# The last residual addition done by accumulating transfers into the output instead of by GpSimd

**Profile.** How to read it: one execution, slowest core, us unless ns; L and a number is a source line. 1 busy time by engine, 2 the same in 40 slices (tenths; PEclk the granted TensorE clock), 3 DMA queues, 4 the chain that set the end, 5 groups by cost and what they waited for, 6 DMA issues and landing times. The chain is left out here.

```text
span 1290.8 us, 33329 instructions
## 1 busy us (share of the span) xinstructions
PE 1117.5 (87%) x11668; PEld 634.1 (49%) x11668; DVE 998.7 (77%) x2750; ACT 850.9 (66%) x1826; POOL 654.5 (51%) x672
## 2 busy tenths in 40 slices
PE   2879999999999996999999999489999999814884
PEld 1334444444444443566666666346566665402652
DVE  2769999999999993788898889449999998673223
ACT  0468888888888885556555655258999998523314
POOL 3113444455332410456565666538888887514663
PEclk9989999999999998899999999759999998655998
DMA  4231111111111110000000000013122111041117
GB/s 106 62 95 30 32 31 27 31 33 30 31 35 28 33 32 2 1 2 2 1 2 1 2 2 2 2 37 94 51 53 54 38 39 32 10 139 28 45 42 197
DMA packets 83124, 48.89 MB, mean 38 GB/s; under 512 B 17095, under 2 KB 80016, under 8 KB 82960
## 3 DMA queue, kind: packets, MB, share of 16 engines
q1 hardware_dynamic: 81168, 43.06, 12.4%
q0 software_dynamic: 1792, 3.70, 1.1%
HBM read 16.51 MB, written 10.26 MB: 21 GB/s over the span
## 5 line engine op out<-in xcount | busy, mean ns | idle before, releaser
L551 DVE TENSOR_REDUCE mxsS<-scoreS 128x2 f32<-128x512 f32 x512 | 329.0, 685 | 44.1 <-PE scoreS L657 39.4
L449 ACT ACTIVATE PTS<-stS 128x512 f32<-128x512 f32 x512 | 283.4, 591 | 58.3 <-PE stS L661 58.0
L1780 POOL TENSOR_TENSOR ghid<-gprod,ghid 128x512 f16<-128x512 f32 x144 | 165.4, 1159 | 125.1 <-ACT ghid L1882 123.5
L657 PE MATMUL scoreS<-QK 31*128 31x256 f16 x1024 | 170.7, 282 | 28.4 <-DVE mxsS L551 12.3
L856 POOL TENSOR_TENSOR PTP<-PTP,EP 128x512 f32<-128x512 f32 x128 | 162.8, 1283 | 59.7 <-ACT PTP L1028 59.6
L661 PE MATMUL stS<-QK 32*128 32x256 f16 x1024 | 167.0, 279 | 1.3 <-ACT PTS L449 1.3
L677 PE MATMUL pvS<-PTS,Vx 128*32 128x256 f32 x2048 | 140.5, 393 | 0.5 <-ACT PTS L449 0.4
L1180 DVE TENSOR_SCALAR AP<-score_psP 128x768 int32<-128x768 int32 x128 | 121.6, 950 | 20.9 <-PE score_psP L1309 20.1
L1882 ACT ACTIVATE ghid<-gprod 128x512 f16<-128x512 f32 x144 | 90.0, 625 | 69.7 <-DVE gprod L1977 69.6
L657 PEld LDWEIGHTS scoreS<-QK 31*128 31x128 f16 x1024 | 53.2, 93 | 148.3 <-DVE mxsS L551 90.9
L1876 ACT ACTIVATE gsg<-gate_ps 128x512 f32<-128x512 f32 x144 | 84.7, 588 | 57.9 <-PE gate_ps L1819 57.3
(11 more groups left out here) (314 smaller groups left out, 2230.5 us busy)
## 6 DMA issues: line engine op xcount, KB each, us to landing
QK<-HLS SPq DMA_DIRECT2D x384, 32.0 KB, 1.9
QK<-HLP SPq DMA_DIRECT2D x192, 32.0 KB, 1.9
expert_outputs<-tzero SPq DMA_DIRECT2D x8, 512.0 KB, 5.5
cgot<-expert_outputs SPq DMA_DIRECT2D x16, 256.0 KB, 5.2
X<-in_L_attn_x_dram SPq DMA_DIRECT2D x4, 512.0 KB, 6.0
tokens<-XB SPq DMA_DIRECT2D x16, 128.0 KB, 2.5
out_dram<-X SPq DMA_DIRECT2D x8, 256.0 KB, 2.3
wi<-L_ffn_experts_inter_dram SPq DMA_DIRECT2D x1, 1792.0 KB, 7.9
```

Of the source, the lines that this page charges most:

```text
L449: act.activation(PT[:, n % NPT, :], st_ps[:, (NS * t + n) % 3, :], ACT.Exp, scale=SCALE).then_inc(s_exp, 1)
L551: dve.tensor_reduce(mxs[:, u // 4, :, at], score_ps[:, n % 2, :].rearrange("p (c s) -> p c s", c=TC), AX.X, ALU.max).then_inc(s_max, 1)
L657: scored = pe.matmul(score_ps[:, k, cols], QK[part, new, g, 0, rows], QK[part, new, g, 1, :], start=True, stop=True)
L1780: pool.tensor_tensor(hid[:, n // FC % NHID, 1, c, :], prod[:, n % NPROD, :], hid[:, n // FC % NHID, 0, c, :], ALU.subtract).then_inc(s_hid, 1)
```

**Old kernel.**

- median of three runs: 1293.13 us (1290.77 to 1300.14)
- the profiled execution, its own time: 1292.62 us
- its span in the profile: 1290.8 us
- busy share, PE / DVE / ACT / POOL: 87% / 77% / 66% / 51%
- mean granted TensorE clock: 0.93
- the stage `capped_mixture`: 1174 us to the end of the span

**Reference program.**

```python
x = x + _layernorm(_L0_attn_ref(_layernorm(x), ...))
x = x + _layernorm(_L0_ffn_ref(_layernorm(x), ...))
x = x + _layernorm(_L1_attn_ref(_layernorm(x), ...))
x = x + _layernorm(_L1_ffn_ref(_layernorm(x), ...))

def _L1_ffn_ref(x, router_w, router_b, experts_inter, experts_out):
    ...
    h = jax.nn.relu(jnp.einsum('ceh,ehi->cei', inputs, experts_inter))
    out = jnp.einsum('cei,eih->ceh', h, experts_out) * in_w[..., None]
    combined = jnp.zeros_like(x_flat).at[used_idx].add(out.reshape(-1, hidden))
    combined = combined + x_flat * (noop_w * noop_mask)[:, None]
    return combined.reshape(batch, seq, hidden)
```

**Change tried.** SyncE writes all of X to the output in one transfer of 2 MB at the start of the stage. For each group, when ScalarE has written Y, GpSimd issues a transfer of 256 KB from Y to the output that adds to what stands there (`accum_op`). The first of them waits until X has been written. GpSimd's additions in SBUF and SyncE's eight plain stores are gone. The end of the stage now waits on GpSimd's side for the eight transfers.

```diff
         @block.sync
         def _(sp):
+            sp.dma_start(out.rearrange("b (c p) d -> p (b c) d", p=P), X[:]).then_inc(s_x, 16)
             sp.wait_ge(s_sent[0], 16 * TB * 4)
             sp.wait_ge(s_sent[1], 16 * TB * 3)
             rows = od.rearrange("(c t p) d -> c p t d", c=2, p=P)
@@
                 for c in range(2):
                     sp.dma_start(got[:, c, n * TB:(n + 1) * TB, :], rows[c, :, n * TB:(n + 1) * TB, :])\
                       .then_inc(s_got[n], 16)
-            ot = out.rearrange("b (c p) d -> p (b c) d", p=P)
-            for n in range(NBLK):
-                sp.wait_ge(s_x, n + 1)
-                sp.dma_start(ot[:, TB * n:TB * n + TB, :], X[:, TB * n:TB * n + TB, :]).then_inc(s_out, 16)
-            sp.wait_ge(s_out, 16 * NBLK)
 
         @block.gpsimd
@@
+            ot = out.rearrange("b (c p) d -> p (b c) d", p=P)
+
             def residual(n):
                 pool.wait_ge(s_f, n + 1)
-                part = slice(TB * n, TB * n + TB)
-                pool.tensor_tensor(X[:, part, :], X[:, part, :], Y[:, part, :], ALU.add).then_inc(s_x, 1)
+                pool.dma_start(ot[:, TB * n:TB * n + TB, :], Y[:, TB * n:TB * n + TB, :], accum_op=ALU.add)\
+                    .then_inc(s_out, 16)
@@
                 scatter(e)
+            pool.wait_ge(s_x, 16)
             for n in range(NBLK):
                 residual(n)
+            pool.wait_ge(s_out, 16 * NBLK)
```

**Effect.** The kernel now needs 0.52% more time.

The changed kernel took 1303.01 us at the median (1298.24 to 1312.56, 20 runs) beside 1294.8 us before (1290.77 to 1304.24, 20 runs). The ratio is 1.0052, with a 95% interval of 1.0033 to 1.0072: 0.0052 x 1294.8 = 6.7 us slower, within 4.3 to 9.3 us. (The two medians alone would give 1.0063; each kernel's times spread over some 14 us, so the text goes by the ratio and its interval.) The profiled execution took 1305.26 us, with a span of 1303.5 us.

A forecast was written before the change was run, and what follows sets the result against it. The prediction took the last mixture's tail as a pipeline bound by ScalarE, a group every 1.8 us. About +3 us in the tail and 3 at the front made +6 on 1293.1: 1299 us, range 1293 to 1318.

The forecast's parts named there:

- The estimate for issuing an accumulating transfer, 1 to 2.5 us, and that it would keep the pace: Tail: GpSimd's issue of each in-place adding transfer takes 1 to 2.5 us, beside ScalarE's pace of 1.8 us.
- The rival by which the issue goes by rows and costs 4.5 us each: Tail: eight transfers take 36 us from 1271.8, about 1319 us in all; slower by over 1% had chance 0.30.
- The estimate that the read ahead of the write adds 2 to 4 us to the landing: Tail: the destination is read before it is written, so landing takes 2 to 4 us more than a plain one.
- What the change takes away at the end, 1.3 us of addition and 0.4 of issue: Behind ScalarE's last group: the addition, 1.3 us, and SyncE's issue, 0.4 us, go from the 6.8 us there.
- What the change adds at the end, 5 us less that 1.7: Tail: 2 us of GpSimd's issue and 3 of slower landing, less 1.7 removed, give about +3 us.
- The estimate of 1 to 4 us, say 3, for the store of 2 MB beside the first gathers: Stage start: X's store lasts about 7 us beside the first gathers, while TensorE waits for the fourth; costs 1 to 4 us.
- a delay there isn't made up: GpSimd's gathers and scatters fill most of the stage, so a delay there, estimated at 3 us, stays to the end.
- the front: Start of the last routed mixture, where X's 2 MB store leaves beside the first gathers; put at 3 us.

The follow-up runs named there:

- Both repairs together: Changed kernel with SyncE's store of X held back until the first three experts' gathers landed, and the final wait on SyncE: ratio 1.0013, median 1294.8 us.

**Why the prediction of 1299 us, 6 us slower, held, and which of its steps did not.**

The main cause of the slower time is the tail. From the end of ScalarE's last normalised group to the end of the span the kernel before takes 6.8 to 6.9 us (two traces), the changed kernel 11.3. With only the early store of X added to the kernel before, the tail stays at 6.85 us. With that store held back in the changed kernel, it stays at 11.1. So 4.4 us come from GpSimd's accumulating transfers and from where their end is waited for: with the addition left out of the transfers the tail was 9.3 us, and with the final wait moved back to SyncE 9.2. The early store adds 0.9 us at ScalarE's end. Together that is 5.3 us, within the 4.3 to 9.3 us of the measured ratio of 1.0052. (Of the two traces of the kernel before, the first lacks a stall of 5 to 6 us in the middle of the stage that every other trace has, the second among them; stretches ahead of the tail are therefore compared with the second.)

**The estimate for issuing an accumulating transfer, 1 to 2.5 us, and that it would keep the pace: right.** It took GpSimd 1.28 us for 512 rows of 512 bytes, where ScalarE delivers a group every 1.8 us. The rival by which the issue goes by rows and costs 4.5 us each, with an end near 1319 us, is refuted. (Its own working, 36 us where 12.2 stood, gives 1316.9 us and names nothing for the rest.)

**The estimate that the read ahead of the write adds 2 to 4 us to the landing: right in size, the reason not shown.** A transfer with the addition landed 5.2 us after its issue (4.7 to 5.0 in the three other kernels that have it); the same transfer without it 2.7 us, and SyncE's plain store before 2.3 us. The addition also costs GpSimd 0.53 us more per issue. The Trainium skill, "Collectives: The Full Stack", section "The bandwidth ceiling: the fold count and why AG ≠ RS ≠ AR", explains the slower of two collective phases by the two source reads that an addition in a DMA engine needs instead of one. The traces agree in direction: with the additions the DMA engines were busy all the time from 1284 us on and moved 98 to 198 GB/s, where the plain store of 2 MB moved about 290. They don't show that the read is the cause. One group of 256 KB every 1.8 us is only 145 GB/s to begin with. The same 2 MB from GpSimd went as 4,224 packets with the addition and as 640 without it, and no run separates the two.

**What the change takes away at the end, 1.3 us of addition and 0.4 of issue, with the stores' landing behind them as the path: wrong.** The prediction took the 6.8 us before as addition, issue, landing and a fixed closing. In fact SyncE saw the last store landed at 1287.7 us, and the block ended at 1290.2, when GpSimd's DRAIN was over. That DRAIN took 4.7 us behind the last addition (6.0 us from its issue at 1284.0) and ran beside the stores. The last store was seen landed 2.5 us before the barrier opened, so it wasn't what the barrier waited for last. That the DRAIN itself doesn't hang on the stores is likely but not tested: in the three traces with the old additions and stores it took 5,955 ns each time, but the stores follow the additions in the same rhythm in all three. The instructions of the closing line L2043 in the trace of before had shown both ends before the change was made.

**What the change adds at the end, 5 us less that 1.7: mis-sized, because the moved wait was left out.** The prediction gave about +3 us for the tail; it was +4.4. The final wait went from SyncE to GpSimd, so GpSimd sees the landing first, 6.0 us behind ScalarE's end, and only then starts its DRAIN of 4.3 us. With the wait alone moved back to SyncE the DRAIN ended 2.7 us behind the landing instead of 4.4, and the tail was 9.2 us. With the store held back as well it again ended 2.7 us behind the landing, and the tail was 8.8. So about 2.2 us of the 4.4 are the place of the wait, and the other 2.2 remain with the transfers themselves.

**The estimate of 1 to 4 us, say 3, for the store of 2 MB beside the first gathers: the mechanism right, the size at the end too large.** The store of X filled the DMA engines for some 8 us at about 290 GB/s. The fourth gather released TensorE 4.5 us after its issue instead of 2.8, and the first scatter came 2.7 us later than in the second trace of before. The Trainium skill, "DMA: Bandwidth & Descriptors", section "Queues, rings and completion order", has each DMA engine take turns between the queues at packet granularity. The trace agrees only for the end of the store. The first gather was issued at 1176.7 us, and until 1182.2 only the store's packets moved, 5.5 us in which no turn fell to a gather. From 1182.2 to the store's end at 1184.7 packets of both queues moved. With only the early store added to the kernel before, the first gather waited 5.5 us as well; without the store its packets moved 1.9 us behind its issue. The fourth gather, issued at 1180.9, lost only 1.7 us, as the store was nearly over when it was due.

**The step from that delay to the end, "a delay there isn't made up": wrong.** Against the second trace of before, the 2.7 us were still there at the second expert's scatter, 2.5 at the third's and fourth's, 1.4 from the fifth's on, and 0.7 to 0.9 at ScalarE's end. Four traces of kernels with the early store beside the gathers end ScalarE at 116.45 to 116.6 us of the stage; the three without it, first trace of before aside, at 115.5 to 115.7. With the store held back the kernel took 1.0033 of the time before instead of 1.0052, with intervals (1.0013 to 1.0053 and 1.0033 to 1.0072) that overlap, so the step rests on the traces. GpSimd isn't saturated all through: it waits for VectorE's result ahead of four of the scatters in the second trace of before, for 16.5 us in total. What exactly gives the time back wasn't isolated.

So that the sum was near (6 us forecast; 6.7 by the times, 5.3 by the traces) is in part luck, as two errors cancelled: the front was put 2 us too high, the tail 1.4 too low.

**What stays open.** The time with only the wait moved back, 1.0048 (1.0026 to 1.0069), is higher than the traces let expect: 0.9 us at the front and 2.3 in the tail would be 1.0025. Both repairs together, at 1.0013 (0.9993 to 1.0033), fit their 2 us. What the DRAIN waits for isn't settled: it took 4.7 us behind an addition, 4.3 behind landed accumulating transfers, 5.3 behind landed plain ones, and where nobody on GpSimd waited for the landing it ended 6.1 and 6.4 us behind the last issue, both times 2.7 us behind the landing. Nor is the stall in the middle of the stage explained. It lengthens the stretch from first to last scatter from 56.3 to 61 or 62 us in seven of eight traces, a second trace of the unchanged kernel among them, so it doesn't need the change. Whether it is as frequent without the change as with it, two traces of the unchanged kernel can't tell; the 5.3 us found without it already lie within the measured 4.3 to 9.3. Whoever had only the first pair of traces would have charged it to the change.

**What to carry to other kernels.**

At the end of a program, look at the closing line of every engine, not only at the last transfer. Here the final wait was better placed on SyncE, whose DRAIN took 7 ns behind it, than on GpSimd, whose DRAIN of 4.3 us then came behind the landing: the tail was 9.2 us instead of 11.3. A transfer that adds in place saves an engine nothing when its issue (1.28 us here) costs as much as the addition (1.27 us), and it lands later. Before a difference in a middle stretch is charged to a change, take a second trace of the kernel before.

**What the runs showed of the hardware that had not been expected.**

- GpSimd's DRAIN at the end of this block took 6.0 us before and 4.3 after the change, and up to 7.8 us where it ran beside the landing, while its DRAIN at the end of the routing stage before it, read in the trace of before, took 34 ns. It ended last in the kernel before, and the barrier opened 2.5 us behind the landing of the last store.
- A transfer that adds in place costs more at its issue too: 1.28 us against 0.75 us for the same bytes without it, and it goes as 4,224 packets instead of 640 for 2 MB.
- Beside a plain store of 2 MB from SyncE that kept the DMA engines full at about 290 GB/s, no packet of GpSimd's gathers moved for 5.5 us behind the first one's issue, against 1.9 us without the store.
- With the same code ahead of it, the last stage began anywhere between 1165.3 and 1175.8 us.
